# One of the two normalised row tiles of a graph is made by ScalarE instead of VectorE

## Chip, core and metric

The kernel runs on one core of a Trainium2 chip. The metric is the device time of one execution in microseconds (us).

## The reference, cut to what matters

```python
x = x + gnn(layernorm(x), adj, W, a)     # x: 32 graphs, 256 nodes, 128 features
x = x + ffn(layernorm(x), Wr, br, W1, b1, W2, b2)

def gnn(x, adj, W, a):                   # graph attention
    h = x @ W
    e = leaky_relu((h @ a1)[:, :, None] + (h @ a2)[:, None, :], 0.2)
    p = softmax(where(adj > 0, e, -9e15), axis=-1)
    return elu(p @ h)

def ffn(x, ...):                         # 64 experts, the best 2 for each token
    logits = x @ Wr + br
    top, idx = top_k(logits, 2); gates = softmax(top)
    return sum over the two experts e of gate[e] * (relu(x @ W1[e] + b1[e]) @ W2[e] + b2[e])
```

Everything is float32. There are 8192 tokens; layernorm has no learned scale, eps is 1e-5.

## The kernel before

The work has two stages. The first passes over the 32 graphs. A graph is two tiles of 128 nodes (GT = 2). For each graph the kernel computes the attention, adds it to `x_all`, normalises the result a second time, makes the router's logits from it, picks the two experts of each token, and computes for each token and choice a row (`dest`) in a table of tokens sorted by expert. GpSimd then scatters the normalised rows to DRAM with four indirect DMAs for each graph (L456). The second stage runs over 192 tiles of sorted rows: it loads a tile, applies the expert of that tile and scatters the result back (L464). At the end the two results of each token are gathered, weighted and added to `x_all`.

Each engine has its own queue, written out by hand and executed in order; engines meet through counting semaphores. In the first stage the work is pipelined over the graphs: the body n of each engine's loop holds steps of different graphs, `step(n - k)`. The order inside a body is fixed in the code:

- VectorE (L853 to L898), body n: `own_ranks(n-5)`, `moments(n-3)`, `places(n-5)`, `minus_elu(n-2)`, `top_score(n)`, `x_moments`, `residual(n-2)`, `x_sums`, `tops(n-4)`, `minus_half_square(n-3)`, `top_names(n-4)`, `times_var(n-3)`, `row_tails(n-4)`, `refined(n-3)`, `one_over_sum(n-1)`, `one_hots(n-4)`, `x1_stats(n-2)`, `normal_rows(n-3)`.
- ScalarE (L560 to L581), body n: `scale_h(n-2)`, `exp_scores(n-3)`, `exp_o(n-4)`, `below_one(n-4)`, `above(n-2)`, `copy_x2T(n-6)`, `copy_pT(n-3)`, `log_var(n-5)`, `copy_xT(n)`, `guess(n-5)`.
- TensorE (L1121 to L1148), body n: `scores(n-2)`, `rank(n-7)`, `project(n-1)`, `turn_x2(n-6)`, `turn_p(n-3)`, `turn_x(n)`, `logits(n-6)`, `attend(n-3)`.

A body n of VectorE runs beside the body n + 2 or n + 3 of the other two.

The steps that the text speaks of are these. `one_over_sum` (L705) takes the reciprocal of the softmax's sums; `exp_o` (L530) waits for it and makes the exponential of the attention's output; `below_one` (L536) makes max(0, 1 - exp) of it; `minus_elu` (L710) on VectorE waits for that. `above` (L510) makes a part of the scores from `ps_z`, and `top_score` (L697) on VectorE waits for it. `refined` (L750) writes `rstd`, one over the standard deviation. `normal_rows` (L759) makes (x - mean) * rstd for the two tiles of the graph and writes them to `rows[g % 4]`, the buffer that GpSimd scatters from. `turn_x2` (L1057) transposes these rows, `copy_x2T` (L555) copies the result to SBUF, `logits` (L1067, L1070) multiplies it with the router's weights, and `tops` (L769) waits for the logits. Until loop body 18 VectorE also makes statistics of x for graphs six ahead (`x_moments`, `x_sums`: L681, L687). In two bodies it has more: `half_counts` (L807) when half of the graphs are placed, and `early_tiles` (L841) four graphs later.

After the loop VectorE, with TensorE, makes the table of the tiles and ends it with `tile_r` (L937) and `tile_e` (L939). SyncE loads the first tile of sorted rows (L396) when `tile_r` is there and the scatters of buffers 0 and 1 have landed.

Of the kernel before, what the change touches and what calls it, by code (L numbers as in the profile page):

```python
# [7 lines left out]
ALU, ACT, AX = mybir.AluOpType, mybir.ActivationFunctionType, mybir.AxisListType  # L8

P = 128  # L10
NG, NN, D = 32, 256, 128
T = NG * NN
NT = T // P
GT = NN // P
# [14 lines left out]
NR, NH, NS = 4, 3, 4  # L29
# [19 lines left out]
def build(nc, x, adj, W, a, Wr, br, W1, b1, W2, b2, out):  # L49
# [12 lines left out]
    with ctx:  # L62
        def sb(name, shape, dt=F32):
            return ctx.enter_context(nc.sbuf_tensor(name, shape, dt))
# [4 lines left out]
        def sem(name):  # L69
            return ctx.enter_context(nc.semaphore(name))  # L70

        x_all = sb("x_all", [P, NT, D])
# [5 lines left out]
        def early(*shape, dt=F32, parts=P):  # L78
# [7 lines left out]
            if len(shape) == 3:  # L86
# [41 lines left out]
        rows = [tok[:, i * GT:(i + 1) * GT, :] for i in range(NR)]  # L128
# [17 lines left out]
        rstd = [sb(f"rstd{i}", [P, 2, GT]) for i in range(NS)]  # L146
        negmax = [sb(f"negmax{i}", [P, GT]) for i in range(2)]
        rden = [sb(f"rden{i}", [P, GT, 2]) for i in range(2)]
        colb = sb("colb", [P, NE], BF16)
        dest = [sb(f"dest{i}", [P, GT * TOPK], U32) for i in range(2 * NR)]  # L150
        gate = sb("gate", [P, TOPK, NT])

        start_col = sb("start_col", [NE, 2])
# [14 lines left out]
        mom = wide[:, 5 * TILES:5 * TILES + NG * 4 * GT].rearrange("p (g k i m) -> p g k i m", g=NG, k=2, i=GT)  # L168
# [11 lines left out]
        bias = [sb(f"bias{i}", [P, WC]) for i in range(NB)]  # L180
# [43 lines left out]
        xn2_done, xn2_turned, xn2T_done, lg_done = (  # L224
            sem(s) for s in ("xn2_done", "xn2_turned", "xn2T_done", "lg_done"))
        top_done, topi_done, tail_done, hot_done, rank_done, ranks_done, dest_done = (
            sem(s) for s in ("top_done", "topi_done", "tail_done", "hot_done", "rank_done", "ranks_done",
                             "dest_done"))
        scattered = [sem(f"scattered{i}") for i in range(NR)]
        counted, ends_done, left, left_done, copied, half_plan, plan, tin_ps, hots_done, table_ps = (  # L230
            sem(s) for s in ("counted", "ends_done", "left", "left_done", "copied", "half_plan", "plan",
# [49 lines left out]
        def live(g):  # L281
            return 0 <= g < NG

        def wait_past(engine, sem, count):
            if count > 0:
                engine.wait_ge(sem, count)
# [188 lines left out]
        def _(act):  # L475
# [6 lines left out]
            def head_y0(b):  # L482
                act.wait_ge(hmom_done, b + 1)
                act.wait_ge(fill_done, 1)
                nc.scalar.activation(logv_h[:, HEAD[b]], mom_h[:, HEAD[b], 1], ACT.Ln, bias=eps[:, 0:1])\
                    .then_inc(hlog_done, 1)
                act.wait_ge(hlog_done, b + 1)
                nc.scalar.activation(y0_h[:, HEAD[b]], logv_h[:, HEAD[b]], ACT.Exp, scale=-0.5)\
                    .then_inc(hy0_done, 1)

            def copy_xT(g):
                act.wait_ge(x_turned_ps, g + 1)
                wait_past(act, h_ps_done, g - 1)
                nc.scalar.copy(xT_g[g % 2], ps_xT).then_inc(xT_done, 1)

            def scale_h(g):
                r, r_done, r_count = ln1_scale(g)
                act.wait_ge(h_ps_done, g + 1)
                act.wait_ge(r_done, r_count)
                wait_past(act, o_done, g + 1 - NH)  # L500
                for i in range(GT):
                    ins = nc.scalar.activation(h[g % NH][:, i, 2:2 + HE], ps_h[:, i, :], ACT.Copy,
                                               scale=r[:, i:i + 1])
                ins.then_inc(h_done, 1)

            def above(g):
                act.wait_ge(z_done, g + 1)
                wait_past(act, p_turned, g - 1)
                for i in range(GT):
                    ins = nc.scalar.activation(score[g % 2][:, i, :], ps_z[:, i, :], ACT.Relu,  # L510
                                               bias=h[g % NH][:, i, 2 + D:3 + D], scale=(1 - ALPHA) / ALPHA)
                ins.then_inc(relu_done, 1)

            def exp_scores(g):
                act.wait_ge(score_done, g + 1)
                for i in range(GT):
                    ins = nc.scalar.activation(score[g % 2][:, i, :], score[g % 2][:, i, :], ACT.Exp,  # L517
                                               bias=negmax[g % 2][:, i:i + 1], scale=-1.0)
                ins.then_inc(prob_done, 1)

            def copy_pT(g):
                act.wait_ge(p_turned, g + 1)
                wait_past(act, o_done, g - 1)
                nc.scalar.copy(pT[g % 2], ps_pT).then_inc(pT_done, 1)  # L524

            def exp_o(g):
                act.wait_ge(rden_done, g + 1)
                wait_past(act, x1_done, g - 1)
                for i in range(GT):
                    ins = nc.scalar.activation(elu[g % 2][:, i, :], ps_o[:, i, 2:HE], ACT.Exp,  # L530
                                               scale=rden[g % 2][:, i, 0:1])
                ins.then_inc(u_done, 1)

            def below_one(g):
                act.wait_ge(u_done, g + 1)
                nc.scalar.activation(elu[g % 2], elu[g % 2], ACT.Relu, bias=onecol[:, 0:1], scale=-1.0)\  # L536
                    .then_inc(um_done, 1)

            def log_var(g):
                act.wait_ge(mom_done, g + 1)  # L540
                if live(g + AHEAD_1):
                    act.wait_ge(xmom_done, g + 1)
                nc.scalar.activation(logv[g % 2][:, kinds(g), :], mom[:, g, kinds(g), :, 1], ACT.Ln,
                                     bias=eps[:, 0:1]).then_inc(log_done, 1)
# [7 lines left out]
            def copy_x2T(g):  # L552
                act.wait_ge(xn2_turned, g + 1)
                wait_past(act, lg_done, g - 1)
                nc.scalar.copy(xn2T[g % 2], ps_x2T).then_inc(xn2T_done, 1)  # L555

            copy_xT(0)
            head_y0(0)
            act.wait_ge(fill_done, FILLS)
            for n in range(NG + 6):  # L560
                if live(n - 2):
                    scale_h(n - 2)
                if live(n - 3):
                    exp_scores(n - 3)
                if live(n - 4):
                    exp_o(n - 4)
                    below_one(n - 4)
                if live(n - 2):
                    above(n - 2)
                if n == 2:  # L570
                    head_y0(1)
                if live(n - 6):
                    copy_x2T(n - 6)
                if live(n - 3):
                    copy_pT(n - 3)
                if live(n - 5):
                    log_var(n - 5)
                if 0 < n < NG:
                    copy_xT(n)
                if live(n - 5):  # L580
                    guess(n - 5)  # L581
# [18 lines left out]
            for c in range(CHUNKS):  # L600
                act.wait_ge(ys_in[c], 16)
                for t in range(c * per, (c + 1) * per):
                    ins = nc.scalar.activation(res_v[:, t, 1, :], res_v[:, t, 1, :], ACT.Copy,
                                               scale=gate[:, 1, t:t + 1])
# [3 lines left out]
        def _(dve):  # L608
# [145 lines left out]
            def normal_rows(g):  # L754
                q = g % NR
                dve.wait_ge(rstd_done, g + 1)
                wait_past(dve, scattered[q], (g // NR) * GT * TOPK * 16)
                for i in range(GT):
                    ins = nc.vector.tensor_scalar(  # L759
                        rows[q][:, i, 0:D], x_all[:, g * GT + i, :], mom[:, g, 0, i, 0:1],  # L760
                        rstd[g % NS][:, 0, i:i + 1], ALU.subtract, ALU.mult)
                ins.then_inc(xn2_done, 1)

            def tops(g):
                dve.wait_ge(lg_done, g + 1)
# [87 lines left out]
            for n in range(NG + 6):  # L853
# [43 lines left out]
                if live(n - 3):  # L897
                    normal_rows(n - 3)  # L898
# [6 lines left out]
            def step(ins):  # L905
# [23 lines left out]
                                           op0=ALU.is_ge, op1=ALU.subtract).then_inc(hots_done, 1)  # L929
            dve.wait_ge(hots_done, 2)  # L930
            nc.vector.scalar_tensor_tensor(out=rv_b, in0=tnum[:, :], scalar=row_of[:, 0:1], in1=oh_b,
                                           op0=ALU.add, op1=ALU.mult).then_inc(plan, 1)
# [62 lines left out]
            for c in range(CHUNKS):  # L995
                dve.wait_ge(ys_in[c], 16)
                for t in range(c * per, (c + 1) * per):
                    nc.vector.scalar_tensor_tensor(  # L998
                        out=x_all[:, t, :], in0=res_v[:, t, 0, :], scalar=gate[:, 0, t:t + 1],
                        in1=x_all[:, t, :], op0=ALU.mult, op1=ALU.add).then_inc(sum1_done, 1)  # L1000
# [6 lines left out]
        def _(pe):  # L1007
# [44 lines left out]

            def turn_x2(g):
                pe.wait_ge(xn2_done, g + 1)
                wait_past(pe, xn2T_done, g)
                for i in range(GT):
                    ins = nc.tensor.transpose(ps_x2T[:, i * P:(i + 1) * P], rows[g % NR][:, i, 0:D], ident[:, :])  # L1057
                ins.then_inc(xn2_turned, 1)
# [168 lines left out]
```

## Time and profile before

| | |
|---|---|
| median of 3 runs | 502.78 us (501.29 to 504.15) |
| the profiled execution | 499.16 us |
| its span | 496.7 us |
| mean granted clock of TensorE | 0.939 of full speed |
| VectorE (DVE) busy | 395.6 us, 80% of the span |
| ScalarE (ACT) busy | 289.9 us, 58% |
| TensorE (PE) busy | 403.3 us, 81% |
| GpSimd (POOL) busy | 317.9 us, 64% |

The span runs from the first to the last instruction; the execution's own time has some 2.5 us around it. The shares are means over the whole span: the pass over the graphs takes about its first 200 us, the expert stage follows, and the weighted sum closes it.

### The profile page before, as it was taken

The numbers are of one execution on the slowest core, as the hardware profiler recorded it, in microseconds if no ns is written. First come the engines' busy times: TensorE is split into PE (matmuls) and PEld (weight loads), VectorE is DVE, ScalarE is ACT, GpSimd is POOL, SyncE is SP. The second block draws the span as 40 slices with busy tenths as digits, with TensorE's granted clock in tenths as the row PEclk, the third lists the DMA queues.
The fourth block names the chain that finished last, engine by engine and source line by source line (L and its number), as shares of the span: only waits on it lengthen the run. The fifth ranks groups of instructions, "written<-read, shape, count | busy, mean of one in ns | idle before, by whom it ended". The sixth has DMA issues, their size and how long they took to land.

```text
span 496.7 us, 14442 instructions
## 1 busy us (share of the span) xinstructions
PE 403.3 (81%) x3412; PEld 366.4 (74%) x3413; DVE 395.6 (80%) x2089; ACT 289.9 (58%) x902; POOL 317.9 (64%) x345
## 2 busy tenths in 40 slices
PE   6779999999999866999989999899989899895000
PEld 4668888888989744689888888888878889884000
DVE  5799999999999986477777777777676777774497
ACT  3788888888989830254545444455545445452492
POOL 1007777777777777377777777777677777777000
PEclk9999999999999975999999999999999999998555
DMA  7899979597349375333433333333333332220899
GB/s 212 260 245 313 337 214 281 157 269 168 111 120 270 110 223 163 91 106 103 108 84 91 106 96 97 83 87 102 86 93 89 83 91 66 55 50 7 298 386 329
DMA packets 95221, 77.48 MB, mean 156 GB/s; under 512 B 11337, under 2 KB 85850, under 8 KB 95186
## 3 DMA queue, kind: packets, MB, share of 16 engines
q1 hardware_dynamic: 84258, 59.66, 43.7%
q0 software_dynamic: 10240, 17.09, 10.7%
q10 hardware_dynamic: 688, 0.33, 0.3%
q8 instruction: 14, 0.23, 0.2%
q14 instruction: 21, 0.17, 0.1%
HBM read 47.12 MB, written 38.40 MB: 172 GB/s over the span
## 4 chain that ended last, share of the span: by engine, by line
DVE 41%; issue 21%; DMA 16%; PE 7%; DVEq 7%; POOL 4%; ACT 2%; POOLq 1%; SPq 1%; ACTq 0%
DMA expert_results<-tok,dest 12%; DVEq L263 6%; DVE scratch L697 4%; POOL expert_results L464 4%; DVE scratch L775 3%; DVE tok L759 3%; DVE x_all L998 3%; DVE scratch L710 3%; DVE stats L723 3%; DVE tok L981 2%; DVE x_all L717 2%; DVE scratch L681 2%; DVE scratch L793 2%; DVE scratch L769 2%; DVE dest L799 2%
## 5 line engine op out<-in xcount | busy, mean ns | idle before, releaser
L464 POOL DMA_INDIRECT expert_results<-tok,dest x192 | 189.4, 986 | 66.7 <-issue 55.4
L592 ACT ACTIVATE wide<-bank,bias 128x128 f32<-128x128 f32 x384 | 119.9, 363 | 138.2 <-PE bank L1181 130.4
L1181 PE MATMUL bank<-wide 128*128 128x128 f32 x768 | 119.9, 279 | 18.5 <-DVE wide L953 18.3
L1199 PE MATMUL bank<-w,wide 128*128 x768 | 119.5, 278 | 2.5 <-issue 0.5
L1181 PEld LDWEIGHTS bank<-wide 128*128 128x128 f32 x768 | 100.7, 191 | 24.8 <-DVE wide L953 24.6
L1199 PEld LDWEIGHTS bank<-w,wide 128*128 128x128 f32 x768 | 100.8, 191 | 8.1 <-issue 8.1
L456 POOL DMA_INDIRECT early_rows<-tok,dest x64 | 64.4, 1006 | 53.9 <-DVE dest L799 38.9
L456 POOL DMA_INDIRECT late_rows<-tok,dest x64 | 62.0, 969 | 20.1 <-issue 19.2
L981 DVE COPY tok<-bank 128x128 f32<-128x128 f32 x192 | 55.0, 287 | 22.6 <-DMA expert_results<-tok,dest 21.8
L945 DVE COPY wide<-bank 128x128 f32<-128x128 f32 x192 | 55.1, 287 | 17.0 <-PE bank L1174 14.1
L953 DVE COPY wide<-w1b 128x256 f32 x192 | 64.5, 336 | 0.0
L948 DVE SCALAR_TENSOR_TENSOR dest<-tok,cole 128x1 uint32<-128x1 f32 x192 | 40.3, 210 | 28.5 <-issue 28.5
L1174 PE MATMUL bank<-ident,tok 128*128 128x128 f32 x192 | 52.5, 274 | 1.8 <-DMA tok<-early_rows 1.8
L1201 PE MATMUL bank<-ident,bias 128*128 128x128 f32 x192 | 52.3, 272 | 0.0
L952 DVE COPY bias<-w1b 128x3 f32 x192 | 40.7, 212 | 0.0
L1049 PE MATMUL bank<-scratch 128*128 128x130 f32 x256 | 35.7, 283 | 4.4 <-ACT scratch L524 3.8
L1049 PEld LDWEIGHTS bank<-scratch 128*128 128x128 f32 x256 | 31.1, 191 | 5.2 <-ACT scratch L524 4.5
L1031 PEld LDWEIGHTS bank<-ident,scratch 128*128 128x128 f32 x256 | 33.5, 191 | 1.3
L1031 PE MATMUL bank<-ident,scratch 128*128 128x128 f32 x256 | 33.7, 274 | 0.0
L530 ACT ACTIVATE scratch<-bank,rden 128x128 f32<-128x128 f32 x64 | 20.0, 364 | 17.9 <-DVE rden L705 16.5
L517 ACT ACTIVATE scratch<-scratch,negmax 128x256 f32<-128x256 f32 x64 | 29.3, 518 | 0.4 <-DVE negmax L697 0.3
L1174 PEld LDWEIGHTS bank<-ident,tok 128*128 128x128 f32 x192 | 27.5, 143 | 2.4 <-DMA tok<-early_rows 2.4
(175 smaller groups left out, 712.9 us busy)
## 6 DMA issues: line engine op xcount, KB each, us to landing
tok<-late_rows SPq DMA_DIRECT2D x130, 66.0 KB
w1b<-L_ffn_W SPq DMA_DIRECT2D x8, 1024.0 KB
w<-L_ffn_W SPq DMA_DIRECT2D x16, 512.0 KB
w1b<-expert_results SPq DMA_DIRECT2D x8, 1024.0 KB, 13.3
early_rows<-scratch SPq DMA_DIRECT2D x1, 4224.0 KB
late_rows<-scratch SPq DMA_DIRECT2D x1, 4224.0 KB
late_rows<-early_rows SPq DMA_DIRECT2D x64, 66.0 KB
out<-x_all SPq DMA_DIRECT2D x8, 512.0 KB, 8.6
```

What stands on the lines that cost most here:

```text
L456: pool.indirect_dma_start(out=xs_a if g < MID else xs_b, out_offset=bass.IndirectOffsetOnAxis(ap=dest[q][:, TOPK * i + k:TOPK * i + k + 1] ...
L464: pool.indirect_dma_start(out=ys, out_offset=bass.IndirectOffsetOnAxis(ap=ydest[k], axis=0), in_=yout[k % NB], in_offset=None, bounds_chec ...
L592: ins = nc.scalar.activation(hT[q][:, c, :], f_h[q][:, c, :], ACT.Relu, bias=bias[k % NB][:, c:c + 1])
L945: nc.vector.tensor_copy(xT[k % 2], f_xT[k % 2])
L953: nc.vector.tensor_copy(wbuf[k % 2], w1b[:, bass.ds(e, 1), 0:HID]).then_inc(fed[k % NB], 1)
L981: nc.vector.tensor_copy(yout[k % NB], f_y[k % NB]).then_inc(y_done[k % NB], 1)
L1031: ins = mm(ps_z[:, i, j * P:(j + 1) * P], h[g % NH][:, j, 3 + D:4 + D].to_broadcast([P, P]), ident[:, :], **more)
L1049: ins = mm(ps_o[:, i, :], pT[g % 2][:, j, i * P:(i + 1) * P], h[g % NH][:, j, 0:HE], start=(j == 0), stop=(j == GT - 1))
L1174: nc.tensor.transpose(f_xT[k % 2], xin[k % NB][:, 0:D], ident[:, :]).then_inc(x_turned[k % NB], 1)
L1181: ins = mm(f_h[q][:, c, :], wbuf[q][:, c * P:(c + 1) * P], xT[q], start=True, stop=True)
L1199: mm(f_y[k % NB], hT[k % 2][:, c, :], w2[:, bass.ds(e[k], 1), c, :], start=(c == 0), stop=False)
L1201: mm(f_y[k % NB], bias[k % NB][:, HC:WC].to_broadcast([P, P]), ident[:, :], is_transpose=True, start=False, stop=True).then_inc(y_ps[k % N ...
```

## The change

`normal_rows` on VectorE makes only the first of the two row tiles. For the second it computes a column `shift` = -mean * rstd. ScalarE has a new step, `second_rows(n - 6)`, put between `exp_scores(n - 3)` and `exp_o(n - 4)`. It waits for `shift` and computes x * rstd + shift, an Identity activation with a scale column and a bias column. `turn_x2` waits for both.

```diff
+        shift = [sb(f"shift{i}", [P, 1]) for i in range(2)]
+        shift_done, second_rows_done = sem("shift_done"), sem("second_rows_done")
...
+            def second_rows(g):
+                act.wait_ge(shift_done, g + 1)
+                nc.scalar.activation(rows[g % NR][:, 1, 0:D], x_all[:, g * GT + 1, :], ACT.Identity,
+                                     bias=shift[g % 2][:, 0:1], scale=rstd[g % NS][:, 0, 1:2]).then_inc(second_rows_done, 1)
...
                 if live(n - 3):
                     exp_scores(n - 3)
+                if live(n - 6):
+                    second_rows(n - 6)
                 if live(n - 4):
                     exp_o(n - 4)
...
                 dve.wait_ge(rstd_done, g + 1)
                 wait_past(dve, scattered[q], (g // NR) * GT * TOPK * 16)
-                for i in range(GT):
-                    ins = nc.vector.tensor_scalar(
-                        rows[q][:, i, 0:D], x_all[:, g * GT + i, :], mom[:, g, 0, i, 0:1],
-                        rstd[g % NS][:, 0, i:i + 1], ALU.subtract, ALU.mult)
-                ins.then_inc(xn2_done, 1)
+                nc.vector.scalar_tensor_tensor(
+                    out=shift[g % 2][:, :], in0=mom[:, g, 0, 1, 0:1], scalar=-1.0, in1=rstd[g % NS][:, 0, 1:2],
+                    op0=ALU.mult, op1=ALU.mult).then_inc(shift_done, 1)
+                nc.vector.tensor_scalar(
+                    rows[q][:, 0, 0:D], x_all[:, g * GT, :], mom[:, g, 0, 0, 0:1],
+                    rstd[g % NS][:, 0, 0:1], ALU.subtract, ALU.mult).then_inc(xn2_done, 1)
...
             def turn_x2(g):
                 pe.wait_ge(xn2_done, g + 1)
+                pe.wait_ge(second_rows_done, g + 1)
```

## Rows read from the trace of the kernel before

**Rows 1.** Busy time (and count) by stretches: clock, DMA share, GB/s last

```profile
31.00:110.00 79.00, 73.30 (x656) 64.89 (x653) 78.86 (x466) 68.37 (x211) 55.77 (x56) 1.00 0.94 259
110.00:180.00 70.00, 64.72 (x591) 57.70 (x589) 69.70 (x400) 62.12 (x188) 52.96 (x55) 1.00 0.59 156
180.00:205.00 25.00, 17.46 (x107) 11.59 (x105) 12.20 (x61) 1.60 (x6) 17.63 (x19) 0.59 0.64 186
```

**Rows 2.** Timeline of DVE, first half: start us, us, what

```profile
82.31 0.18 DVE L705 RECIPROCAL rden<-bank 128x4 f32<-128x4 f32 x1
...
83.12 0.59 DVE L759 TENSOR_SCALAR tok<-x_all,wide,rstd 128x128 f32<-128x128 f32 x2
...
84.41 0.60 DVE L710 SCALAR_TENSOR_TENSOR scratch<-bank,rden,scratch 128x128 f32<-128x128 f32 x2
84.93 0.41 DVE L697 CUSTOM_DVE_ANT_0 scratch<-bank,scratch 128x256 f32<-128x256 f32 x1
...
86.49 0.33 DVE L769 MAX8 scratch<-bank 128x8 f32<-128x64 f32 x2
...
88.38 0.59 DVE L759 TENSOR_SCALAR tok<-x_all,wide,rstd 128x128 f32<-128x128 f32 x2
```

**Rows 3.** Timeline of ACT in the same graph

```profile
82.53 0.63 ACT L530 ACTIVATE scratch<-bank,rden 128x128 f32<-128x128 f32 x2 [0.66 <-DVE rden L705]
83.19 0.51 ACT L536 ACTIVATE scratch<-scratch,onecol 128x256 f32<-128x256 f32 x1
83.60 0.82 ACT L510 ACTIVATE scratch<-bank,scratch 128x256 f32<-128x256 f32 x2
84.31 0.37 ACT L555 COPY scratch<-bank 128x256 f32<-128x256 f32 x1
```

**Rows 4.** Timeline of DVE, second half

```profile
125.01 0.61 DVE L759 TENSOR_SCALAR tok<-x_all,wide,rstd 128x128 f32<-128x128 f32 x2
...
126.84 0.41 DVE L697 CUSTOM_DVE_ANT_0 scratch<-bank,scratch 128x256 f32<-128x256 f32 x1
...
127.86 0.35 DVE L769 MAX8 scratch<-bank 128x8 f32<-128x64 f32 x2
...
129.77 0.58 DVE L759 TENSOR_SCALAR tok<-x_all,wide,rstd 128x128 f32<-128x128 f32 x2
...
139.34 0.58 DVE L759 TENSOR_SCALAR tok<-x_all,wide,rstd 128x128 f32<-128x128 f32 x2
...
145.23 0.59 DVE L759 TENSOR_SCALAR tok<-x_all,wide,rstd 128x128 f32<-128x128 f32 x2
```

**Rows 5.** Timeline of ACT and of PE, second half

```profile
130.97 0.37 ACT L555 COPY scratch<-bank 128x256 f32<-128x256 f32 x1
...
131.44 0.34 PE L1067 MATMUL bank<-scratch 1*128 1x128 bf16 x3
131.71 0.66 PE L1070 MATMUL bank<-scratch 128*128 128x64 f32 x4
```

**Rows 6.** Groups of ACT instructions by form, 31 to 110 us: busy us, mean ns, idle before

```profile
L530 ACT ACTIVATE scratch<-bank,rden 128x128 f32<-128x128 f32 x30 | 9.4, 364 | 10.1 <-DVE rden L705 10.1
...
L536 ACT ACTIVATE scratch<-scratch,onecol 128x256 f32<-128x256 f32 x15 | 7.6, 509 | 0.5
...
L543 ACT ACTIVATE logv<-wide,eps 128x4 f32<-128x4 f32 x15 | 4.5, 301 | 0.0
L549 ACT ACTIVATE y<-logv 128x4 f32<-128x4 f32 x15 | 3.2, 217 | 0.0
```

**Rows 7.** Timeline at the end of the pass: DVE, POOL, DMA queue of SP

```profile
201.28 0.35 DVE L937 TENSOR_SCALAR tile_r<-bank 1x192 int32<-1x192 f32 x1 [2.50 <-PE bank L1166]
...
202.16 0.96 POOL L456 DMA_INDIRECT late_rows<-tok,dest  x1 [0.30 <-issue]
202.52 11.80 SPq L396 DMA_DIRECT2D tok<-early_rows  x13
```

## The prediction

> **What bounds the kernel now.** I read the busy time by stretches first, because the page's shares are means over stages that differ. The change touches only the pass over the 32 graphs. There VectorE is busy 78.86 of the 79 us from 31 to 110, and 69.70 of the 70 us from 110 to 180; ScalarE has 68.37 and 62.12, TensorE 73.30 and 64.72, all at granted clock 1.00, TensorE's upper level of 2.4 GHz [rows 1]. So VectorE sets the period of a graph, and a microsecond taken from it is worth something as long as nothing else turns late.
>
> Then I read VectorE's timeline. From one `normal_rows` (L759) to the next it is 83.12 to 88.38, 5.26 us per graph in the first half of the pass [rows 2]. In the second half, where the statistics of later x tiles (L681, L687) are over, it is 125.01 to 129.77, 4.76 us [rows 4]. ScalarE's timeline shows its one idle spot in a graph: 0.66 us ahead of `exp_o` (L530), released by VectorE's reciprocal (L705) [rows 3]. The reciprocal runs from 82.31 to 82.49 and `exp_o` starts at 82.53, a hand-over of 0.04 us [rows 2, 3]. That spot looks like room for the new activation. What matters is which event of VectorE it waits for.
>
> Last I looked at GpSimd: it issued 55 scatters in the 70 us of the second half, 1.27 us each with the gap, so 5.09 us for the four of a graph [rows 1]. It is slower there than VectorE, trails it, and ends its last scatter at 203.12 [rows 7]. The expert stage starts when VectorE has written the table of rows (L937, done at 201.63); SyncE's first load is issued at 202.52, ahead of GpSimd's end [rows 7]. So the chain through VectorE sets the start of the expert stage, and nothing in that stage (the rest of the time) is changed.
>
> **The change part by part.**
> *VectorE.* One of two tensor_scalars per graph goes. The two take 0.59 us together [rows 2]; consecutive instructions overlap by 0.08 (L710 runs for 0.60 and L697 starts 0.52 after it [rows 2]), so the pair is worth 0.51 and one of it 0.25 us. What comes in is one scalar_tensor_tensor on a column of 128x1. No row has that shape; its bounds are nothing in pitch and the 0.30 of half an L759 pair, and I take 0.14 us long and 0.12 in pitch, a little under the reciprocal of four columns with its 0.18 [rows 2]. VectorE's own work falls by 0.13 us a graph.
>
> *ScalarE.* One activation of 128x128 from SBUF to SBUF with a bias and a scale that are both columns. No row has two columns. Lower bound: L530, a scale column, 128x128 from PSUM, 364 ns. Upper bound by addition: L536 has a bias column, 128x256, SBUF to SBUF, 509 ns [rows 6]; half its width is worth 0.09 us (L530 without a column, 0.364 - 0.084 = 0.28, against 0.37 for the copy of 256 columns, L555 [rows 3]); a second column is worth the difference of L543 with one and L549 without, 301 - 217 = 84 ns [rows 6]. 0.509 - 0.09 + 0.084 = 0.50 us. I take 0.50, as it counts each operand; with 0.10 overlap (L510 has two in 0.82 and L555 starts 0.71 after it began [rows 3]) the pitch is 0.40. The low end gives 0.26, and one more unforeseen step of 0.1 would give 0.50.
>
> On this price the Trainium skill, "ScalarE: Activation LUTs", section "What ACT_TABLE_LOAD costs", says that a column operand adds about 93 ns to an activation and that neighbours overlap by as much; from its figures (280 ns + 0.833 per element + 93) an estimate is 0.48 us with pitch 0.39, and the sum would be 0.3 us smaller. The same page says, under "Table sets", that identity lies in every function set, so that it would bring no table load; the trace of before has no Identity, and that stays to be seen.
>
> *The new wait, and what is queued behind it.* `second_rows(n-6)` stands in ScalarE's order between `exp_scores(n-3)` and `exp_o(n-4)`. It waits for `shift(n-6)`, and VectorE computes that at the head of `normal_rows`, the last step of its loop body n-3; the reciprocal for which `exp_o(n-4)` waited stands in the same body, ahead of it (the one-hots and two bn_stats lie between). In the trace: reciprocal at 82.31, L759 at 83.12, 0.81 us later [rows 2]. So `exp_o` is no longer released at 82.49. It starts after shift (0.14), the hand-over (0.04) and the activation's pitch (0.40): 0.58 us after the start S of the shift, at 83.70 instead of 82.53. Behind it are queued `below_one`, `above` and the copy `copy_x2T`, and VectorE waits for the first two in the same graph: `minus_elu` (L710) needs `below_one`, `top_score` (L697) needs `above`.
>
> Before, L697 started 84.93 - 83.12 = 1.81 us after S, with no wait [rows 2]. Now, along ScalarE: S + 0.58, then 0.66 from L530's start to L536's, 0.41 to L510's, 0.82 for the two of L510, 0.04 to hand over [rows 3]: S + 2.51. (L710 is released at S + 0.58 + 0.66 + 0.51 + 0.04 = S + 1.79, formerly S + 1.29, and its 0.52 ends before 2.51, so L697 is the one that decides.) The work that formerly hid ScalarE's chain, VectorE's own row tile, ranks, moments and places, is too short to hide 2.51.
>
> From L697's start to the next shift nothing changes on VectorE: 88.38 - 84.93 = 3.45 us [rows 2]. The loop is closed, since the next shift again holds back ScalarE: period 2.51 + 3.45 = 5.96 us against 5.26, +0.70 a graph. It holds for the shifts of graphs 0 to 14 (the loop bodies 4 to 18 that still have x statistics): 15 x 0.70 = 10.5 us.
>
> *Second half.* By the same sum 2.51 + (129.77 - 126.84 = 2.93) = 5.44 [rows 4]. But here a second link is later. `copy_x2T` starts 0.71 after L510 [rows 3], at S + 0.58 + 0.66 + 0.41 + 0.71 = S + 2.36; TensorE's `logits` start 131.44 - 130.97 = 0.47 after it and end at 131.71 + 0.66 = 132.37, 1.40 after the copy's start [rows 5]: S + 3.76, and with 0.04 `tops` (L769) may start at S + 3.80. VectorE alone would be there at 2.51 + (127.86 - 126.84 = 1.02) = 3.53 [rows 4]. So the period is 3.80 + (129.77 - 127.86 = 1.91) = 5.71 us against 4.76: +0.95. (In the first half L769 comes 1.56 after L697 [rows 2], at S + 4.07, and this link is covered.) It holds for the shifts 15 to 27 without the two cycles in which VectorE has the half-way plan (the steps `half_counts` and `early_tiles`). Such a cycle took 145.23 - 139.34 = 5.89 us [rows 4], its extra work lies between shift and L697 and hides the wait by itself, so it changes by -0.13 at most; both are taken at -0.1. 11 x 0.95 - 0.2 = 10.3 us. The period is then above GpSimd's 5.09, which thus no longer trails: the price isn't absorbed there.
>
> *Tail.* Shifts 28 and 29 have no `top_score` behind them, but still a `minus_elu`: 1.79 instead of 1.29, +0.5 each; the last two win 0.13 each. +0.7 us. The table follows later by all of it. GpSimd's last four scatters start with dest of graph 31 and end some 2 us ahead of the table; the weight loads on SyncE, paced by `attend`, only move later within the pass. `turn_x2` on TensorE waits for both halves: second_rows ends at S + 0.18 + 0.50 = 0.68, the old pair at S + 0.59, and TensorE wants it at S + 0.6; 0.1 us, hidden since the `logits` wait anyway.
>
> **Sum**: 10.5 + 10.3 + 0.7 = +21.5 us. The profiled execution took 499.16 us (span 496.7), so 520.7. The median of the runs is 502.78, 3.6 above the profiled one; as their median I predict 524.3 us.
>
> One rule speaks for the change. First the row: GpSimd's scatters go on at 1.27 us each while two L759 per graph run [rows 1]. The Trainium skill, "SBUF — State Buffer", box "The 'DVE blocks DMA' trap (SWDGE)", says that a VectorE operation with one source in its two-port mode shuts GpSimd out of writing descriptors while it lasts, so that each one moved away frees GpSimd. By that rule 16 x 0.25 = 4 us would come off GpSimd's second half (an estimate). It is part of the first rival below, as GpSimd must bound for it to count.
>
> **The rivals.**
> 1. *ScalarE has room, and VectorE gains.* The new activation goes into the 0.66 us idle [rows 3], VectorE is freed of 0.13 x 28 = 3.6 us. GpSimd's pace would leave the first half's 2 us of it, or all with the rule above. Time 499 to 501. For it: ScalarE has 10 us idle in 79. Against: the idle ends at the reciprocal and the shift is 0.81 later; the point from which it decides is a shift not later than about 0.1 after the reciprocal. 4 in 100.
> 2. *Only the `top_score` link binds.* If the logits come early enough in the second half, its period is 5.44: 11 x 0.68 = 7.5 instead of 10.5. 521 us. For it: the two links are only 0.27 apart. 12 in 100. If in addition the activation has its lower price (pitch 0.26), all 28 cycles shrink by 0.14, 4 us: 517. 8 in 100.
> 3. *The wait costs more.* The column's instruction and the activation are longer by 0.1 each: 28 x 0.2 = 5.6, 530 us. 8 in 100.
> 4. *The clock.* TensorE gets an idle microsecond per graph. From 180 to 205 its granted clock was 0.59 of 2.4 GHz, at 17.46 us busy of 25 [rows 1]. Its busy time of a graph is 73.30/79 x 5.26 = 4.9 us; at 1.2 GHz this would be up to 9.8, against a period of about 5.85: 28 x 3.9 = 110 us more, 634 us. Against: it would still be busy 4.9 of 5.9 us in every graph. 2 in 100.
> 5. *The loop is looser*: some slack (the order of waits, queues running ahead) takes half of it, +10: 513. 4 in 100.
>
> My forecast holds 62 in 100, in 519 to 528. The range for 8 in 10: 514 to 531, from the low price with the single link to rival 3. Faster by over 0.5% (what a measurement of this kernel can tell from no change) 2 in 100 and within 0.5% 2 in 100, both from rival 1 (500.3 divides it); slower 96 in 100.
>
> **What would show it.** The new activation at 0.50 us, waiting in every graph for the shift, 0.8 to 1.0 us of ScalarE idle; the idle ahead of L530 gone. VectorE waiting for L510 ahead of L697, about 0.4 us in each cycle, and for L1070 ahead of L769 in the second half only. L759 to L759 5.96 and 5.71 us, VectorE's busy share under 9 tenths there. GpSimd waiting for dest in both halves. L937 near 223. The forecast is wrong if L697 has no wait, or if the stage behind the table differs in length.

## The result, and the profile after

The changed kernel takes 522.91 us (median of 6 runs, 521.83 to 524.24) beside 502.99 (501.19 to 504.94) for the kernel before in the same series: a ratio of 1.0406, 95% interval 1.0371 to 1.0440. That is slower by 19.9 us. The forecast was 524.3 us, 21.5 more than before. The profiled execution took 523.6 us with a span of 519.8.

Busy time of the changed kernel by stretches, in the columns of [rows 1]:

```profile
31.00:110.00 79.00, 66.58 (x574) 57.72 (x574) 69.43 (x412) 63.91 (x198) 48.20 (x48) 0.99 0.83 227
120.00:200.00 80.00, 65.43 (x595) 58.37 (x594) 70.52 (x396) 65.36 (x200) 53.59 (x56) 1.00 0.66 165
```

No engine is full any more. VectorE, which had 78.86 of these 79 us [rows 1], has 69.43; TensorE fell from 73.30 to 66.58, GpSimd from 55.77 to 48.20. ScalarE, which got the additional work, is less busy in the stretch than before (63.91 for 68.37), since fewer graphs pass in it. When everyone's share falls, look for a loop of waits. It is in the timeline of VectorE, the answer to [rows 2]; the last line is the start of the next graph's:

```profile
84.42 0.18 DVE L714 RECIPROCAL rden<-bank 128x4 f32<-128x4 f32 x1
...
85.30 0.14 DVE L767 SCALAR_TENSOR_TENSOR shift<-wide,rstd 128x1 f32<-128x1 f32 x1
85.36 0.34 DVE L770 TENSOR_SCALAR tok<-x_all,wide,rstd 128x128 f32<-128x128 f32 x1
...
87.06 0.61 DVE L719 SCALAR_TENSOR_TENSOR scratch<-bank,rden,scratch 128x128 f32<-128x128 f32 x2 [0.57 <-ACT scratch L538]
87.78 0.42 DVE L706 CUSTOM_DVE_ANT_0 scratch<-bank,scratch 128x256 f32<-128x256 f32 x1
...
89.36 0.34 DVE L779 MAX8 scratch<-bank 128x8 f32<-128x64 f32 x2
...
91.33 0.14 DVE L767 SCALAR_TENSOR_TENSOR shift<-wide,rstd 128x1 f32<-128x1 f32 x1
```

and of ScalarE, the answer to [rows 3]:

```profile
85.48 0.49 ACT L561 ACTIVATE tok<-x_all,shift,rstd 128x128 f32<-128x128 f32 x1 [1.12 <-DVE shift L767]
85.88 0.61 ACT L532 ACTIVATE scratch<-bank,rden 128x128 f32<-128x128 f32 x2
86.52 0.51 ACT L538 ACTIVATE scratch<-scratch,onecol 128x256 f32<-128x256 f32 x1
86.93 0.82 ACT L512 ACTIVATE scratch<-bank,scratch 128x256 f32<-128x256 f32 x2
87.64 0.37 ACT L557 COPY scratch<-bank 128x256 f32<-128x256 f32 x1
```

The shift (L767) ends at 85.44, ScalarE's new activation (L561) starts at 85.48, `exp_o` (L532) at 85.88, and the chain behind it ends at 86.93 + 0.82 = 87.75. VectorE's `top_score` (L706) starts at 87.78, 2.48 us after the shift, where it was 1.81 [rows 2]. VectorE shows its wait one instruction earlier, ahead of `minus_elu` (L719: 0.57 us for L538), because that one also comes late. L706 then starts 0.72 us after L719 where it was 0.52 [rows 2]; these 0.20 us are its own wait for `above`, which the view doesn't mark. The reciprocal at 84.42, which used to release `exp_o`, releases nothing now: `exp_o` starts 1.46 us after it instead of 0.22.

In the second half the other link binds, as the timelines of ScalarE, TensorE and VectorE show for one graph:

```profile
163.77 0.37 ACT L557 COPY scratch<-bank 128x256 f32<-128x256 f32 x1
...
164.20 0.34 PE L1078 MATMUL bank<-scratch 1*128 1x128 bf16 x3 [0.93 <-ACT scratch L557]
164.47 0.66 PE L1081 MATMUL bank<-scratch 128*128 128x64 f32 x4
...
164.61 0.42 DVE L726 TENSOR_TENSOR x_all<-x_all,scratch 128x256 f32<-128x256 f32 x1
165.17 0.36 DVE L779 MAX8 scratch<-bank 128x8 f32<-128x64 f32 x2
```

The logits end at 165.13 and `tops` (L779) starts at 165.17, although VectorE was through with L726 at 165.03.

How the time adds up, from the starts of L759 before and of the shift after. The 15 cycles of the first half took 79.41 us and take 89.98, +10.57. The 13 of the second half took 64.44 and take 74.95, +10.51. From there to the table (L937 at 201.28 [rows 7]; L947 after) it was 27.39 and is 28.33, +0.94:

```profile
224.34 0.34 DVE L947 TENSOR_SCALAR tile_r<-bank 1x192 int32<-1x192 f32 x1 [2.43 <-PE bank L1177]
```

And the first cycle begins 1.04 us later (31.08 for 30.04), ahead of any changed instruction. In this profile TensorE's granted clock was 0.53 from 9.0 to 12.5 us, its lower level of 1.2 GHz for most of that time, against 1.00 before, and its eight L1041 took 1.91 us instead of the 1.05 of the same eight before (L1031). That is a matter of the execution and not of the change: experiment 7 is built on the kernel before, and its clock in these microseconds was 0.57.

```profile
9.00:12.50 3.50, 3.39 (x16) 2.50 (x14) 2.16 (x16) 1.03 (x4) 0.00 (x0) 0.53 1.08 369
```

Together 23.06 us; what follows the table is as long as before (519.8 - 224.34 = 295.46 us for 496.7 - 201.28 = 295.42).

One view of the page misleads here. Its chain of work that ended last gives TensorE 31% and VectorE 15% of the span:

```profile
PE 31%; issue 21%; DVE 15%; DMA 14%; DVEq 7%; ACT 6%; POOL 5%; POOLq 1%; SPq 1%; ACTq 0%
```

In each graph it steps from L512, which starts at 86.93, to TensorE's L1050 (the transposes of `turn_p`), which ends then (it ran from 86.48 on for 0.45 in the chain), and goes on along TensorE. This is a closer rival than it looks: L1050 ends 0.01 to 0.02 us ahead of L512 in nearly every graph of this profile. But L512 follows L538 by 0.41 us, the distance of [rows 3], in which nothing was waited for. And the two keep their distance because both hang on the shift: the transposes of `turn_x2` (L1068), which stand right ahead of L1050, start 0.10 us after the end of L561 in most graphs. In experiment 3 below, where `turn_x2` doesn't wait for ScalarE, L512 starts 0.33 us before L1050 ends, so it doesn't wait for it:

```profile
88.51 0.60 PE L1050 MATMUL bank<-ident,scratch 128*128 128x128 f32 x4
...
88.78 0.82 ACT L512 ACTIVATE scratch<-bank,scratch 128x256 f32<-128x256 f32 x2
```

### The profile page after: what moved, and what is told of

It reads as the page before. It is cut to its first block, busy times and chain, and to the rows that moved or that the text cites. A ratio compares the mean times of both kernels' runs of the same rounds, so it can differ in the third digit from the quotient of the medians.

```text
span 519.8 us, 14475 instructions
## 1 busy us (share of the span) xinstructions
PE 407.8 (78%) x3412; PEld 369.1 (71%) x3413; DVE 396.7 (76%) x2089; ACT 299.7 (58%) x934; POOL 318.2 (61%) x345
## 3 DMA queue, kind: packets, MB, share of 16 engines
q0 software_dynamic: 10240, 17.09, 10.3%
## 4 chain that ended last, share of the span: by engine, by line
PE 31%; issue 21%; DVE 15%; DMA 14%; DVEq 7%; ACT 6%; POOL 5%; POOLq 1%; SPq 1%; ACTq 0%
DMA expert_results<-tok,dest 11%; DVEq L265 5%; POOL expert_results L466 5%; PE bank L1041 5%; PE bank L1059 4%; PE bank L1081 4%; ACT scratch L512 3%; PE bank L1032 3%; DVE x_all L1008 3%; PE bank L1050 2%; PE bank L1078 2%; PE bank L1068 2%; DVE tok L991 2%; ACT scratch L557 2%; PE bank L1192 1%
## 5 line engine op out<-in xcount | busy, mean ns | idle before, releaser
L962 DVE COPY bias<-w1b 128x3 f32 x192 | 38.2, 199 | 0.0
L561 ACT ACTIVATE tok<-x_all,shift,rstd 128x128 f32<-128x128 f32 x32 | 15.8, 493 | 38.2 <-DVE shift L767 37.2
L1041 PEld LDWEIGHTS bank<-ident,scratch 128*128 128x128 f32 x256 | 35.1, 198 | 1.4
L1041 PE MATMUL bank<-ident,scratch 128*128 128x128 f32 x256 | 35.3, 283 | 0.0
L719 DVE SCALAR_TENSOR_TENSOR scratch<-bank,rden,scratch 128x128 f32<-128x128 f32 x64 | 19.5, 346 | 17.4 <-ACT scratch L538 16.9
L1078 PE MATMUL bank<-scratch 1*128 1x128 bf16 x96 | 11.3, 224 | 26.5 <-ACT scratch L557 26.5
## 6 DMA issues: line engine op xcount, KB each, us to landing
early_rows<-scratch SPq DMA_DIRECT2D x1, 4224.0 KB, 23.1
```

Source lines behind the costliest of these rows:

```text
L1041: ins = mm(ps_z[:, i, j * P:(j + 1) * P], h[g % NH][:, j, 3 + D:4 + D].to_broadcast([P, P]), ident[:, :], **more)
```

## Experiments

The theory: the cost is the place of the wait. ScalarE, whose queue is in order, waits for an event at the end of VectorE's loop body ahead of `exp_o`, `below_one` and `above`, which were released 0.8 us earlier and which VectorE needs in the same graph. Rivals: ScalarE's additional 0.4 us costs wherever it stands; the logits' link alone binds; TensorE binds.

**1. All the work, another place.** In ScalarE's body, `second_rows` stands behind `below_one`.

```diff
                 if live(n - 3):
                     exp_scores(n - 3)
-                if live(n - 6):
-                    second_rows(n - 6)
                 if live(n - 4):
                     exp_o(n - 4)
                     below_one(n - 4)
+                if live(n - 6):
+                    second_rows(n - 6)
                 if live(n - 2):
                     above(n - 2)
```

> The changed kernel, with second_rows moved on ScalarE from ahead of exp_o to between below_one and above; the work is all there. Theory (the place of the wait is the cost): exp_o is released by the reciprocal again, and the shift is there before ScalarE comes to second_rows, 0.48 us after it. L697 comes at 1.74 us after the shift, period 1.74 + 3.45 = 5.19 in the first half (before 5.26). In the second half copy_x2T is 0.4 later than before and the logits bind: 4.94 to 5.1 instead of 4.76, 2 to 4 us over the half. Sum: 503 to 506 us. Rival (ScalarE's extra 0.4 us of work is the cost, wherever it stands): 28 x 0.4 = 11 us, 514 us or more, up to 523 as now.

Measured: 502.23 us against 502.59, ratio 0.9992 (0.9969 to 1.0016), 0.8 us below the expected range. Moving one step in one queue gives back the whole loss. ScalarE's timeline of this kernel:

```profile
88.75 0.63 ACT L532 ACTIVATE scratch<-bank,rden 128x128 f32<-128x128 f32 x2 [0.18 <-DVE rden L714]
89.42 0.51 ACT L538 ACTIVATE scratch<-scratch,onecol 128x256 f32<-128x256 f32 x1
89.83 0.48 ACT L561 ACTIVATE tok<-x_all,shift,rstd 128x128 f32<-128x128 f32 x1
90.21 0.81 ACT L512 ACTIVATE scratch<-bank,scratch 128x256 f32<-128x256 f32 x2
```

`exp_o` is released by the reciprocal again and L561 waits for nothing. The period of the first half is 5.18 us (expected 5.19, before 5.26), that of the second mostly 4.85 to 5.06 (expected 4.94 to 5.1, before 4.76). The rival of the length falls.

**2. The same place, an earlier event.** `second_rows` stays ahead of `exp_o`, and VectorE computes the shift directly behind `refined`, before the reciprocal.

```diff
                 if live(n - 3):
                     refined(n - 3)
+                    shift_of(n - 3)      # the wait for the row buffer and the shift, moved here
                 if live(n - 1):
                     one_over_sum(n - 1)
```

> The changed kernel, with the shift computed on VectorE right behind refined, ahead of the reciprocal; second_rows stays ahead of exp_o. The work is all there. Theory: second_rows is released some 0.1 us before the reciprocal's old start and takes its 0.4 us out of ScalarE's 0.66 us of idle; exp_o starts 0.45 to 0.6 us later than before the change and L697's release is just covered by VectorE: 5.15 to 5.3 in the first half. In the second half ScalarE had only some 0.15 us idle a graph, so it becomes the bound at about 5.0 to 5.1. Sum: 502 to 507 us. Rival (ScalarE's length is the cost): 514 us.

Measured: 504.06 us, ratio 1.0029 (1.0005 to 1.0053), in the range: all but 1.5 of the 20 us are gone. The period of the first half is 5.25, of the second 4.92 to 4.98 in most graphs. Either side of the wait can be mended.

**3. The wait without the activation.**

```diff
             def second_rows(g):
                 act.wait_ge(shift_done, g + 1)
-                nc.scalar.activation(rows[g % NR][:, 1, 0:D], ...)
...
             # VectorE computes the shift, then both row tiles; turn_x2 doesn't wait for second_rows_done
```

> VectorE makes both row tiles as before and also the shift; ScalarE waits for the shift ahead of exp_o and then makes nothing of it: the added wait without the added activation. Theory: L697 at 0.18 + 1.93 = 2.11 us after the shift instead of 2.51; first half 2.11 + 3.45 = 5.56 (+0.30 x 15 = 4.5 us), second half by the logits 0.18 + 0.66 + 0.41 + 0.71 + 1.40 + 0.04 + 1.91 = 5.31 (+0.55 x 11 = 6 us), tail some 0.3: 503 + 11 = 514 us. Rival (the wait is hidden in ScalarE's idle time, the activation costs): 503 to 505 us.

Measured: 511.72 us, ratio 1.0191 (1.0140 to 1.0242), 2.3 us below the 514 that were expected. The periods in most graphs are 5.57 and 5.28 us where 5.56 and 5.31 were worked out. Here the wait stands at L532 itself:

```profile
87.52 0.14 DVE L765 SCALAR_TENSOR_TENSOR shift<-wide,rstd 128x1 f32<-128x1 f32 x1
...
87.70 0.63 ACT L532 ACTIVATE scratch<-bank,rden 128x128 f32<-128x128 f32 x2 [1.05 <-DVE shift L765]
```

**4. The activation without the wait.** The kernel before, with an activation of the same size on ScalarE ahead of `exp_o`, which reads constant columns and writes a tile that nobody reads.

```diff
+            def second_rows(g):
+                nc.scalar.activation(spare[:, :], x_all[:, g * GT + 1, :], ACT.Identity,
+                                     bias=eps[:, 0:1], scale=onecol[:, 0:1])
```

> VectorE as before the change; ScalarE makes an extra activation of the same size with constant columns ahead of exp_o, to a tile that nobody reads, and waits for nothing: the added activation without the added wait. Theory: in the first half it fits into the 0.66 us idle (period 5.26), in the second ScalarE has 0.15 us idle, so the period becomes about 5.0 instead of 4.76: 3 us at most, partly hidden behind GpSimd's 5.09. 503 to 506 us. Rival (the activation's length costs in each graph): 28 x 0.4 = 11, 514 us.

Measured: 502.26 us, ratio 0.9981 (0.9954 to 1.0008): nothing. The groups of its ScalarE instructions from 31 to 110 us, in the columns of [rows 6]:

```profile
L533 ACT ACTIVATE scratch<-bank,rden 128x128 f32<-128x128 f32 x30 | 9.4, 364 | 4.4 <-DVE rden L714 4.4
...
L561 ACT ACTIVATE spare<-x_all,eps,onecol 128x128 f32<-128x128 f32 x15 | 7.5, 500 | 0.0
```

The idle time ahead of `exp_o` went from 10.1 us [rows 6] to 4.4; the activation sits in it. The expected 3 us at most of the second half did not come either (its periods mostly stayed at 4.75 to 4.77). ScalarE had not only the 0.15 us ahead of `exp_o`: between the starts of `copy_x2T` and `copy_pT` it had 0.35 us before (130.97 and 131.32) and has 0.25 here (131.09 and 131.34).

The two halves of the change by themselves cost 9.1 us (511.72 - 502.59) and nothing; together 19.9. They don't add: the activation is free only while it runs before ScalarE's release, and the wait puts it behind.

**5. The gain alone, where it can be had.** The place of experiment 1, but ScalarE makes the second tile only for graphs 0 to 14; from 15 on VectorE makes both.

```diff
             def second_rows(g):
+                if g >= 15:
+                    return
                 act.wait_ge(shift_done, g + 1)
...
             # normal_rows(g): shift and one tile for g < 15, both tiles as before for the others
```

> The first experiment (second_rows between below_one and above), but ScalarE makes the second tile only for graphs 0 to 14, where VectorE also has the statistics of x; from graph 15 on VectorE makes both as before. Theory: the period of the first half falls by 0.09 us a graph, as measured in the first experiment (5.18 for 5.27), the second half stays at 4.76: 1.0 to 1.5 us less than before, 501.3 us, ratio 0.997. Rival (GpSimd's scatters, not VectorE, set the end of the pass): no change, since its 5.06 to 5.09 us a graph from graph 16 on remain, though they too start 1.2 us earlier.

Measured: 501.05 us against 501.29, ratio 0.9989 (0.9963 to 1.0014): no gain that can be told. The periods of the first half are 5.18 as expected. But twice VectorE has to wait for the row buffer, which GpSimd's scatters of four graphs earlier must have left:

```profile
120.41 0.60 DVE L779 TENSOR_SCALAR tok<-x_all,wide,rstd 128x128 f32<-128x128 f32 x2 [1.19 <-DMA early_rows<-tok,dest]
...
190.44 0.60 DVE L779 TENSOR_SCALAR tok<-x_all,wide,rstd 128x128 f32<-128x128 f32 x2 [1.15 <-DMA late_rows<-tok,dest]
```

Two waits, 2.3 us, are more than the 15 x 0.09 that were won. In this profile the first is not there because VectorE is earlier. The last scatter of the graph in question (graph 13, the 56th scatter) was issued at 109.88 before (the first two lines) and at 110.06 here (the third):

```profile
109.88 0.99 POOL L456 DMA_INDIRECT early_rows<-tok,dest  x1 [0.30 <-issue]
118.97 0.59 DVE L759 TENSOR_SCALAR tok<-x_all,wide,rstd 128x128 f32<-128x128 f32 x2
...
110.06 0.99 POOL L459 DMA_INDIRECT early_rows<-tok,dest  x1 [0.30 <-issue]
```

VectorE came to the buffer 9.09 us after it before (at 118.97, without a wait) and 9.16 us after it here (at 120.41 - 1.19 = 119.22). What differs is the landing, which came 10.35 us after the issue here and in at most 9.09 before; experiments 1 and 7 show no such wait at this graph. So the margin for these landings is thin, and this execution missed it. How often others do, and so what became of the gain in the median, isn't shown.

**6. Which link binds.** The changed kernel with `copy_x2T` ahead of `above` on ScalarE.

```diff
+                if live(n - 6):
+                    copy_x2T(n - 6)
                 if live(n - 2):
                     above(n - 2)
...
-                if live(n - 6):
-                    copy_x2T(n - 6)
```

> The changed kernel with ScalarE's copy_x2T moved from behind above to ahead of it. Tests that L697 (top_score) binds in the first half and L769 (tops) in the second. Theory: above comes 0.26 us later (the pitch of the copy), so the first half goes from 5.96 to 6.2 us a graph; copy_x2T starts 0.7 us earlier, so the logits no longer bind in the second, and the period there is that of L697, 2.50 + 0.26 + 2.93 = 5.69 instead of 5.77. Sum: +0.25 x 15 - 0.08 x 11 = +3 us on the changed kernel, 525 to 527 us. If only the logits bound, it would gain: 519 us or less; if neither bound, no change.

Measured: 526.61 us, ratio 1.0492 (1.0455 to 1.0528). That is 25.3 us above the kernel before of the same series, where the changed kernel was 19.9 above that of its own; from the first shift to the table the profiles have 198.64 us for 193.26. These 5.4 us are more than the 3 that were expected. The 15 cycles of the first half make 3.9 of them (93.90 for 89.98), their period is mostly 6.22 us: there `top_score` binds, and an earlier `copy_x2T` only harms. The 13 of the second half change by 0.2 (75.13 for 74.95). In its cycles without the plan the period is 5.73 on average for 5.75: the logits let go and `top_score` catches it. The half-way plan's cycle took 6.36 for 5.88, and 1.3 us came behind the 28 cycles; neither had been worked out. VectorE's timeline there shows the wait in its new place:

```profile
166.34 0.61 DVE L719 SCALAR_TENSOR_TENSOR scratch<-bank,rden,scratch 128x128 f32<-128x128 f32 x2 [0.57 <-ACT scratch L538]
167.34 0.42 DVE L706 CUSTOM_DVE_ANT_0 scratch<-bank,scratch 128x256 f32<-128x256 f32 x1 [0.39 <-ACT scratch L512]
```

This also speaks against the chain of the page: an order of two ScalarE steps moves the period by just the pitch of the copy, with TensorE's work as it was.

**7. The most that it could bring.** The kernel before, with the second row tile left out from graph 4 on (the router sees older rows there).

```diff
-                for i in range(GT):
+                for i in range(GT if g < NR else 1):
```

> The kernel before with the second row tile left out from graph 4 on (the buffer keeps the rows of four graphs earlier): VectorE gets the whole gain and nobody pays. It bounds what moving the tile can bring. Theory (VectorE sets the period in both halves): 5.27 - 0.25 = 5.02 in the first half, 11 x 0.25 = 2.8 us; in the second VectorE would be at 4.51, but GpSimd at 5.06 to 5.09 and TensorE at about 4.75 bind and the wait for landed scatters comes up. Sum -3 to -4 us: 499 to 500. Rival (VectorE bounds to the end of the pass): 28 x 0.25 = 7 us, 495.5.

Measured: 501.29 us against 501.29, ratio 0.9981 (0.9952 to 1.0010). Even VectorE's whole 0.25 us a graph, paid by nobody, buys nothing that can be measured; less than was expected. Its period does fall, to 5.07 and in the second half mostly to 4.55 to 4.8. Then it meets GpSimd in `normal_rows` of the last graph, where it waits 3.51 us. From the first cycle to the table it takes 169.56 us (30.96 to 200.52) for 171.24 before (30.04 to 201.28). But the first load of the expert stage is not released by the table (200.52 + 0.34): it follows SyncE's copies of left-over rows, 172.52 us after the first cycle began, for 172.48 before:

```profile
188.02 0.35 DVE L759 TENSOR_SCALAR tok<-x_all,wide,rstd 128x128 f32<-128x128 f32 x1 [3.51 <-DMA late_rows<-tok,dest]
...
200.52 0.34 DVE L937 TENSOR_SCALAR tile_r<-bank 1x192 int32<-1x192 f32 x1 [2.04 <-issue]
...
196.28 6.02 SPq L369 DMA_DIRECT2D late_rows<-early_rows  x8
203.48 28.67 SPq L396 DMA_DIRECT2D tok<-early_rows  x24
```

**8 to 10. Is it SyncE's copies?** The 64 copies (L369), 0.9 to 1.0 us each with two portions of weights between them, ended at 199.5 in the profile of before, at 202.3 in experiment 7 and at 205.8 in experiment 1, where the first load came at 206.84, 3.4 us after the table. So SyncE's last weights were issued ahead of the copies.

```diff
+            sp.wait_ge(b1_done, 1)
+            for q in range(len(W1_AT), W_PARTS):
+                load_w1(q)
+                load_w2(q)
             sp.wait_ge(left_done, 1)
             sp.wait_ge(pads_out, 32)
...
                 turn_of += COPY_TURNS
-                sp.wait_ge(b1_done, 1)
-                load_w1(q)
-                load_w2(q)
```

In the kernel before:

> The kernel before with SyncE's last two portions of expert weights issued before the 64 copies of left-over rows instead of between them, so that SyncE's chain of copies ends some 10 us earlier (190 to 195 instead of 199.5 to 206). Theory formed from the traces (in many executions the copies, not the table, release the first load of the expert stage): the first load is at the table's time plus 0.9 us in each run; median 1 to 2.5 us below before's. Rival (the table sets it in nearly all executions, copies only seldom): no change.

In the version of experiment 5:

> The version in which ScalarE makes the second tile between below_one and above for the first 15 graphs, with the weights issued before the copies too. Theory (its 1.2 us were hidden behind SyncE's copies): 1 us below the previous run of this call. Rival (GpSimd's scatters or the last graph's logits hold the table back): equal to the previous run.

In the changed kernel:

> The changed kernel with the weights issued before the copies. Theory: in the changed kernel the copies ended at 211.9 and the table at 224.7, so they don't hold anything: 522.9 us as before this edit, within 1 us. Rival (the weights' traffic itself matters): a change of the same size as in the first run of this call.

Measured, beside 499.84 us for the kernel before in this series: 502.76 (ratio 1.0060, 1.0034 to 1.0086), 500.81 (1.0017, 0.9993 to 1.0042) and 522.74 (1.0465, 1.0418 to 1.0512). The first is a miss: slower. The edit brought a cost of its own. In its profile VectorE waits 1.18 us for a landing of the scatters (L760 at 120.98). In the cycle behind it, of 8.28 us, it waits three times for TensorE, 2.81 us in all, and the table comes at 206.64 instead of 201.28, so that the load is released by the table. The weights' traffic now lies beside the scatters of graphs 13 to 16, and experiment 9, with the same edit, has such a cycle of 8.28 too. But experiment 5 has the same wait for a landing without this edit, so that the traffic as the cause is argued and not shown. The copies ended at 201.4. Whether they hold back the kernel before in most of its executions is thus not settled. The second came out 1.95 us below the first, on the side that was expected (1 us); the intervals of the two overlap, so it is a hint and no more. The third is open. Its 522.74 us are the 522.91 of the changed kernel, as was expected because the copies there end at 211.9, far ahead of the table. But the two were taken in different series, and the kernel before took 499.84 us in this one and 502.99 in the other. Against that it costs 22.9 us here for 19.9, 3.0 more, as much as the edit cost the kernel before (2.92); the rival that the weights' traffic itself matters isn't excluded. The intervals of the two ratios (1.0418 to 1.0512 and 1.0371 to 1.0440) overlap.

## Why the prediction was right

- *VectorE sets the period, and the rest of the kernel doesn't change.* Right; the time behind the table agrees to 0.04 us.
- *The price of the activation*, 0.50 us with pitch 0.40 by addition of operands: measured 493 ns and 0.40 (L561 at 85.48, L532 at 85.88); 500 ns in experiment 4. The lower bound, the row with one column (364 ns), would have given 0.14 too little. The estimate from the Trainium skill's "ScalarE: Activation LUTs", section "What ACT_TABLE_LOAD costs", was 0.48 us with pitch 0.39, and the trace agrees within 13 ns. As its section "Table sets" has it, Identity brought no table load: ScalarE has one at 2.19 us and none in the pass.
- *The price of the shift*: 0.14 long as taken, but 0.06 in pitch (85.30 to 85.36) where 0.12 stood. VectorE's own work thus fell by 0.19 us a graph and not by 0.13, which changed nothing, as VectorE waits.
- *The new wait and who is queued behind it.* Right, the core of it: L706 at 2.48 us after the shift (2.51 worked out), L719 at 1.76 (1.79). Experiments 1 and 2 show that it is the place, 3 and 4 what each part costs. The wait to be seen was put at 0.4 us ahead of L697; by the prediction's own numbers it is 2.51 - 1.79 - 0.52 = 0.20 there, which is what was measured, and the larger part (0.57) lies ahead of L719. ScalarE's idle time ahead of the activation was 1.12 us where 0.8 to 1.0 stood.
- *First half* +0.70 a graph, 10.5 us: measured 10.57. Behind the first cycle (6.56 for 5.75) the periods are 5.91 to 6.03; in the longer ones L794, the one-hots, took 0.47 instead of 0.39.
- *Second half*, by the logits, 5.71 a graph and 10.3 us: measured 5.66 to 5.86 and 10.51. The two cycles with the plan changed by -0.16 and -0.11 (-0.1 was taken). Experiment 6 shows the two links where they were put, though close to each other, so rival 2 was wrong.
- *Tail* +0.7: measured 0.94.
- *The sum*: 21.5; the profiles differ by 23.1 at the table, 1.04 of it by TensorE's clock at the start, and the medians by 19.9.
- *What the prediction carried over from profile to median* is the step that missed, and luck hid it in part. It added the sum to a median that stood 3.6 us above the profiled execution. After the change this gap is -0.7 (522.91 for 523.6), so the step put the forecast 4.3 us too high. The sum itself was 2.9 too low for the two profiled executions, which differ by 24.4 (523.6 - 499.16): 1.0 by the clock at the start, 0.5 by the cycles and the tail, and 1.3 outside the span. The two errors cancel to the 1.4 us by which the forecast is high. Why the profiled execution of before was shorter than all six timed ones isn't shown; SyncE's copies, which ended at 199.5 in it, are a candidate that experiments 8 to 10 left open.
- *Rival 1's price.* The prediction would have left 2 us or more to a version that has no wait. Experiment 7 won 1.7 us up to the table, in which a wait of 3.5 us for GpSimd's landed scatters is contained, and lost them in its profile to SyncE's copies, one more queue, which the prediction had looked at only for its weights.
- *The rule that GpSimd gains* (the Trainium skill, "SBUF — State Buffer", box "The 'DVE blocks DMA' trap (SWDGE)"), by which 4 us would come off the second half. It isn't seen there: with one L759 less, ten scatters of experiment 7 take 12.67 us (178.44 to 191.11), and 12.63 before (178.16 to 190.79). In the first half the mean scatter is shorter, 971 ns in experiment 7 for 1006; what shortened it isn't shown, as the long ones of before (1.15 us, one at 101.90) lie clear of the L759 at 98.92 and 104.18.

## What to carry to other kernels

An engine's idle time is room only for work that is ready when that time begins: before work is moved there, look up which event ends the idle time, and whether the new work's input comes before it. In an in-order queue put the step that waits longest behind those whose results others need in the same turn; here moving one step behind two others was worth 20 us. And before an engine that is 99% busy is relieved, see what stands next to it: with 0.25 us a graph taken off VectorE, the median didn't move, and the profile shows VectorE waiting for GpSimd's landed scatters and the first load waiting for SyncE's copies.

## What the runs showed of the hardware

In the profile of the changed kernel TensorE was granted 0.53 of its full clock from 9.0 to 12.5 us, with work in nearly all of it, where the profile of before had 1.00 for the same instructions; what followed came 1.0 us later. It differed from execution to execution (0.57 in experiment 7, 1.00 in experiment 10, whose pass over the graphs is that of the changed kernel), and the recorded clock doesn't tell the start of the pass by itself: in experiment 10 the first cycle began at 31.4 us, with a clock of 1.00 from 9.0 to 12.5. An activation from SBUF with two column operands took 493 to 500 ns, one with a single column from PSUM 364 [rows 6]. GpSimd's scatters were issued every 1.27 us for most of the second half, but in the first half of the kernel before about one in four took 1.15 us instead of 0.96, and the next came 1.45 us after its start (101.90 and 103.35). A scatter can land late: the last one of graph 13 landed 10.35 us after its issue in experiment 5, and in at most 9.09 before.
